# Order of copies, centring and parts in the first four blocks of an attention and FFN kernel

## What was changed

The second block of x is loaded in 4 pieces in place of 8. Four small constants are loaded after the last piece of x, in place of after the last piece of the first block. At the end of the second block the copy and squares of its first slot come before the centring of the third set's first half. In the third block the folds of that half come after parts 2 and 3, in place of 0 and 1. In the fourth block the second set runs 4 parts behind the first, in place of 1, the folds come after parts 5 and 6, in place of 2 and 3, and the fourth set's first half is centred before the last parts, in place of after them.

```diff
-    NPART = [8, 8, 8, 8]
+    NPART = [8, 4, 8, 8]
...
-    sp.wait(xt_landed[0][-1])
+    sp.wait(xt_landed[3][-1])
     t_sgn = l_const[2].start(sp, SGN, sgn_d.ap())
...
-        lag = 3 if b == 0 else 1
+        lag = {0: 3, 3: 4}.get(b, 1)
...
         for k in range(n):
             part(i0, k)
-            if b == 2 and k < 2:
-                for g in (2 * k, 2 * k + 1):
+            if b == 2 and 2 <= k < 4:
+                for g in (2 * k - 4, 2 * k - 3):
                     fold_w(("w", 2, 0), g, both(g))
-                if k == 1:
+                if k == 3:
                     raw_load(("w", 3, 0))
...
-            if b == 3 and 2 <= k < 4:
-                for g in (2 * k - 4, 2 * k - 3):
+            if b == 3 and 5 <= k < 7:
+                for g in (2 * k - 10, 2 * k - 9):
                     fold_w(("w", 2, 1), g, both(g))
-                if k == 3:
+                if k == 6:
                     raw_load(("w", 3, 1))
                     raw_load(("o", 0, 0))
                     raw_load(("o", 1, 0))
+        evacuate(i0)
+        square(i0)
         if b == 1:
             center(("w", 2, 0))
-        evacuate(i0)
-        square(i0)
+        if b == 3:
+            center(("w", 3, 0))
         for k in range(n - lag, n):
             part(i1, k)
         if b == 3:
-            center(("w", 3, 0))
             norm(i0)
             invert(i0)
```

## What the kernel has to compute

```python
x = x + layernorm(attn(layernorm(x), W_q, W_kv, W_o))     # x: 8 x 2048 x 2048
x = x + layernorm(ffn(layernorm(x), W, b, lora_A, lora_B, gate_w, gate_b))

def attn(x, W_q, W_kv, W_o):
    q  = (x @ W_q.T).reshape(B, S, 16, 128)
    kv = (x @ W_kv.T).reshape(B, S, 16, 128)
    qf, kvf = l2_normalize(fft(q)), l2_normalize(fft(kv))
    values = ifft(qf * cumsum(kvf, axis=1)).real
    return values.reshape(B, S, D) @ W_o.T
```

## Baseline

| | before |
|---|---|
| time, median of 3 runs | 1007.2 us (1006.26 to 1009.02) |
| time of the profiled execution | 1006.4 us |
| its span, slowest core | 1004.7 us |
| spans of the 8 cores | 1001.6 to 1004.7 us |
| granted TensorE clock | 0.996 to 0.998 |
| TensorE (PE) busy | 970.1 us (97%) |
| VectorE (DVE) busy | 591.5 us (59%) |
| ScalarE (ACT) busy | 340.1 us (34%) |
| PE's share of the chain that ended last | 95% |

### One profiled run, no edit

The page is one execution under the profiler, slowest core; times in us unless marked ns, Lnnn a source line. Parts: engine busy times, 40 slices in busy tenths (PEclk is TensorE's granted clock), DMA queues, the critical chain, the costliest instruction groups (busy, mean ns, idle before and its releaser), DMA issues.

```text
span 1004.7 us, 13984 instructions; the slowest of 8 cores (1001.6 to 1004.7 us)
## 1 busy us (share of the span) xinstructions
PE 970.1 (97%) x4989; PEld 467.9 (47%) x5089; DVE 591.5 (59%) x856; ACT 340.1 (34%) x570; POOL 62.0 (6%) x118
## 2 busy tenths in 40 slices
PE   3989999999999999999999999999999999999996
PEld 2444444444444444444444444444444444444443
DVE  3135755445554466545468777667766656656566
ACT  5145766766667745565330000000000000000001
POOL 8000000000000000000001000000000000000000
PEclk9999999999999999999999999999999999999998
DMA  9997555565566222211089988888696334243232
GB/s 130 158 167 118 85 84 105 105 109 88 86 118 105 64 43 42 43 23 21 1 286 180 172 160 160 146 147 155 132 158 194 96 94 126 64 127 98 91 105 84
DMA packets 67540, 112.23 MB, mean 112 GB/s; under 512 B 37392, under 2 KB 45840, under 8 KB 64912
## 3 DMA queue, kind: packets, MB, share of 16 engines
q0 software_dynamic: 16416, 51.42, 34.6%
q1 hardware_dynamic: 51056, 59.91, 20.6%
HBM read 120.79 MB, written 33.55 MB: 154 GB/s over the span
## 4 chain that ended last, share of the span: by engine, by line
PE 95%; DMA 2%; issue 1%; ACT 0%; POOL 0%; DVE 0%; DVEq 0%; ACTq 0%; POOLq 0%
PE PS L365 43%; PE PS L644 22%; PE PS L831 21%; PE PS L299 3%; DMA XT<-xt 2%; PE PS L783 2%; PE PS L838 1%; PE PS L323 1%; PE PS L404 1%; PE PS L879 0%; POOL WK L98 0%; POOL XT L98 0%; ACT WK L389 0%; ACT XT L911 0%; PE PS L814 0%
## 5 line engine op out<-in xcount | busy, mean ns | idle before, releaser
L365 PE MATMUL PS<-XT,WK 128*128 128x512 bf16 x1999 | 476.9, 379 | 6.0 <-ACT WK L389 2.7
L365 PEld LDWEIGHTS PS<-XT,WK 128*128 128x128 bf16 x2048 | 195.6, 98 | 220.3 <-issue 6.1
L644 PE MATMUL PS<-XT,VH 128*128 128x512 bf16 x1004 | 220.3, 379 | 1.1
L831 PE MATMUL PS<-WK,VH 128*128 128x512 bf16 x808 | 185.6, 379 | 0.6
L644 PEld LDWEIGHTS PS<-XT,VH 128*128 128x128 bf16 x1024 | 100.2, 98 | 120.8
L397 DVE TENSOR_TENSOR WK<-WK 128x1024 bf16<-128x1024 bf16 x60 | 41.5, 692 | 148.3 <-ACT WK L389 147.7
L831 PEld LDWEIGHTS PS<-WK,VH 128*128 128x128 bf16 x819 | 78.9, 98 | 91.0
L656 ACT ACTIVATE SM<-SM 128x1 f32<-128x1 f32 x48 | 14.2, 295 | 260.7 <-DVE SM L692 107.7
L281 ACT ACTIVATE WK<-PS 128x512 bf16<-128x512 f32 x116 | 68.0, 591 | 56.5 <-PE PS L299 55.1
L389 ACT ACTIVATE WK<-PS 128x1024 bf16<-128x1024 f32 x60 | 61.3, 1023 | 32.1 <-PE PS L365 28.5
L847 DVE TENSOR_TENSOR XT<-PS,XT 128x1024 f32<-128x1024 f32 x31 | 37.9, 1223 | 51.8 <-PE PS L814 47.9
(11 more groups left out here) (83 smaller groups left out, 622.9 us busy)
## 6 DMA issues: line engine op xcount, KB each, us to landing
out<-XT SPq DMA_DIRECT2D x15, 1024.0 KB, 5.4
WK<-wkv POOLq DMA_DIRECT2D x16, 512.0 KB, 6.4
WK<-wq POOLq DMA_DIRECT2D x16, 512.0 KB, 6.6
XT<-xt POOLq DMA_DIRECT2D x32, 256.0 KB, 37.5
WK<-wot POOLq DMA_DIRECT2D x16, 512.0 KB, 8.4
wos<-VH SPq DMA_DIRECT2D x32, 256.0 KB, 8.6
XT<-wos SPq DMA_DIRECT2D x4, 2048.0 KB, 9.5
WK<-x POOLq DMA_DIRECT2D x16, 512.0 KB, 8.3
```

Source lines behind the costliest of these rows:

```text
L365: return e.matmul(bank(bk + r), WF[s % 3][:, c * 256 + r * 128:c * 256 + (r + 1) * 128], XT[:, b * 8192 + c * 512:b * 8192 + (c + 1) * 512 ...
L644: return e.matmul(bank(bk), VH[:, c * 2048 + t * 128:c * 2048 + (t + 1) * 128], XT[:, nn * 8192 + c * 512:nn * 8192 + (c + 1) * 512], star ...
L831: pe.do(lambda e, c=c: e.matmul(bank(bk), VH[:, c * 2048 + t * 128:c * 2048 + (t + 1) * 128], wchunk(c, nn * 512, (nn + 1) * 512), start=( ...
```

## On the chip

The edit hardly moved the run time (-0.23%).

| | before | after |
|---|---|---|
| time, median of 10 runs | 1007.16 us (1006.26 to 1009.02) | 1004.91 us (1004.37 to 1005.84) |
| ratio of the times | | 0.9977, 95% interval 0.9967 to 0.9986 |
| time of the profiled execution | 1006.4 us | 1004.66 us |
| its span, slowest core | 1004.7 us (core 6) | 1003.0 us (core 1) |
| mean span of the 8 cores | 1003.4 us | 1002.1 us |

The kernel became faster by about 2.3 us, which is 0.23%. A gain given in us behind a ratio is one minus that ratio, times 1007.2 us.

What follows compares the result with a forecast made beforehand. TensorE was taken to bound the first 90 us, with the loads of x close behind. The terms -2.0 + 2.0 - 0.9 gave about -1 us, so 1006.2 us was predicted, between 1004.0 and 1008.4 us.

Steps and rivals of the forecast that it cites:

- the forecast class: Time of the whole kernel: within 0.3% of before, given a chance of 0.81.
- The second block in four parts costs nothing: Second block of x: loading it in four parts costs 0 us, since its pieces land ahead of TensorE.
- the first piece of the third block: Third block: its first piece of x, behind the raw data, is there at about 52.3 to 53.4 us.
- Copy in front of the centring, 2 us gained: Start of the third block: ScalarE copies before centring; TensorE's wait there is 2.7 us, and 2 us are gained.
- what remains: Third block, with the copy in front: the landing of x remains, its last piece at about 81.3 us.
- Later constants give perhaps 1 us: Loads before the third block: later constants bring its first piece of x perhaps 1 us sooner.
- In the fourth block it waits about 2 us for pieces 3 to 5: Fourth block: TensorE wants a piece every 0.87 us against the queue's 1.65 us, waits about 2 us.
- the 0.9 us wait for the norm goes: End of the fourth block: TensorE's 0.9 us wait for the norm goes, since four parts cover it.
- The sum: Whole kernel: -2.0 us at the copy, +2.0 for pieces of x, -0.9 for the norm, about -1 us.
- way to 1008.5 us: Later queue: fourth block waits 4 us, six parts instead of three follow the last piece; slower by over 0.3%: chance 0.06.

## Afterwards

### Why the prediction was nearly right in its time and wrong in its cause

The prediction said 1006.2 us (1004.0 to 1008.4), within 0.3% of before. Measured were 1004.91 us, a ratio of 0.9977 (0.9967 to 0.9986): inside the range and the forecast class, but the gain of 2.3 us is twice the 1 us forecast.

**The main cause is the load stream, which the prediction treated as a side matter.** With only the two edits of the loads, the second block of x in four pieces and the constants behind the last piece of x, and with centring still in front of the copy, the ratio was 0.9972 (0.996 to 0.9985), which is the whole gain, and the mean over the 8 cores of their spans fell by 1.8 us (1003.3 to 1001.5 us). The larger pieces alone gave 0.9977 (0.9966 to 0.9989). The mechanism: ScalarE waited for the raw data of the third set with a finished bank behind it. With the two edits alone its centring starts at 47.3 us in place of 50.3 us (means over the cores). Centring (2.1 us) and copy (1.0 us) then end before TensorE wants the bank. The wait for the copy, 1.1 us on the mean core and 2.7 us on the slowest, is 0 on all cores.

Copying first removes the same wait by itself, so the wait for the copy doesn't tell the two apart. What only the edits of the loads give is that no other wait takes its place.

**The step that failed: "The second block in four parts costs nothing", with later constants worth perhaps 1 us as the only gain from the loads.** The prediction looked only at whether TensorE would wait for a larger piece. It left out what larger pieces do to the queue and to the order. It put the first piece of the third block at 52.3 to 53.4 us, less perhaps 1 us; on the core that it read, core 6, that piece landed at 53.3 us before and at 50.6 us after. The whole program has 576 packets fewer for the same 112.23 MB (66,964 in place of 67,540), and the larger pieces alone start ScalarE's centring 1.4 us sooner. Parts of 8 matmuls also end the block's first slot 16 matmuls ahead of the block's end in place of 8, so 3.5 us in place of 1.7 us are there for copy and squares. With eight pieces put back into the changed kernel the last piece of x landed 0.7 us later, TensorE waited 0.4 us for a norm on each core, and the ratio was 0.998 (0.997 to 0.9989).

The traces say which of the two counts where. With the larger pieces alone the copy stands right behind the centring on all 8 cores, with the slot already done, so there the gain at the copy is the sooner landing. In the changed kernel, where the copy goes first, the longer cover is what keeps the 0.4 us wait for the norm away.

**"Copy in front of the centring, 2 us gained": not the main cause.** That order and the later folds alone gave 0.9991 (0.9982 to 1.0), 0.9 us. They do remove the wait for the copy, but on 7 cores a wait of 0.45 us for a norm takes its place, and on core 6 waits of 1.6 us for pieces of x; the latter is the landing of x that the prediction named as what remains. On top of the sooner loads there is no wait for the copy left for them to remove, and the kernel with both kinds of edits is not faster than the one with the loads alone.

**"Later constants give perhaps 1 us": about right.** With the constants early again, the changed kernel kept 1.5 us of its 2.3 us (0.9985, 0.9976 to 0.9994), and the raw data landed 0.8 us later (49.2 in place of 48.4 us, means). In the kernel before, with four pieces already in, moving the constants started the centring 1.6 us sooner (48.9 to 47.3 us) and took 0.6 us off the mean core's span. The constants are 68 KB. On core 6 before they were issued at 32.5 to 34.7 us and the last of them had landed at 47.3 us, while the stream ran towards the raw data that mattered; after, they are issued from 78.2 us on, and the first of them that TensorE uses is used at 101.8 us. The Trainium skill, page "DMA: Bandwidth & Descriptors", section "Queues, rings and completion order", says that each DMA engine takes turns between its queues, one packet at a time. The trace agrees as far as it goes: from 30 to 52 us the constants' queue held 3.9% of the engines beside the loads of x, but the order of single packets isn't shown.

**"In the fourth block it waits about 2 us for pieces 3 to 5" and "the 0.9 us wait for the norm goes": both right in kind.** On core 6 the waits for pieces of x after 24 us were 2.0 us, as forecast, though partly by luck: TensorE came there earlier than assumed, and so did the pieces. On the mean core they were 1.2 us (0 to 2.0 us). The norm's 0.9 us went. With the fourth block as before, the changed kernel measured 0.9971 (0.996 to 0.9982), so this part of the change brings nothing that can be measured.

**The sum.** It was -2.0 us at the copy, +2.0 us for pieces of x and -0.9 us at the norm. On core 6, from which it was worked out, the three are -2.7, +1.6 and -0.9 us, which is -2.0 us: the whole wait for the copy went, since x landed sooner, and the 0.4 us that core 6 had already waited for x was left out of the sum. On the mean core they are -1.1, +1.0 and -0.9 us, which is -1.0 us. So a sum from one core hit the mean core by chance, while the time follows the slowest. The prediction's way to 1008.5 us has the same flaw of bookkeeping: its stated 4 us in place of 2 us gives 1008.3 us.

The traced waits don't explain all of the time. Before and loads alone differ by 1.8 us at the first copy of the output weights (102.95 to 101.15 us, means), where their waits differ by 1.2 us. 0.3 us of this is already there at the first matmul on x (21.56 to 21.22 us), where nothing differs in what is ahead of it; that much is scatter between executions. The rest stays open.

### What to carry to other kernels

When an engine waits for data with finished work queued behind it, there are two repairs: reorder the queue, or bring the data sooner. Test the second by itself, since a small load issued just ahead of the critical one, or a load cut into many pieces, can hold it up by more than the reordering saves: here the mean core gained 0.3 us from the reordering alone and 1.2 us from the larger pieces alone. The size of a piece sets three things at once: when the consumer may start, how many packets the queue needs, and how much other work lies between the end of one slot and the end of the next.

A wait taken away is worth only what the next condition behind it allows: here a wait of 0.45 us for a norm took the place of the wait for the copy. And a longer lag between two streams of work on the same pieces buys cover at the end with a faster demand for pieces at the start.

When the metric is the slowest of several cores, work the sum out for each of them. A wait that depends on when data land differs from core to core, and to remove it also narrows the spread: here the mean core gained 1.3 us and the slowest 2.6 us.

### What was not expected of the hardware

Four constants of 68 KB together delayed the raw data of the third set by 0.8 us in one pair of kernels and 1.6 us in another (means of one execution each), where 68 KB at the 160 GB/s of the stream would be 0.4 us. They are 576 packets in the window shown, as against 1,200 packets for 3.48 MB of the stream beside them. Their share of the engines' time, 3.9% of 22 us or 0.9 us, is nearer to the delay than their bytes are.

A piece of 512 KB took as many packets as one of 256 KB: the trace's packets have 1,024 of 2 KB fewer, 512 of 4 KB more and 64 of 4 bytes fewer, 576 fewer in all, which is 144 for each of the four loads saved.

The same stage of the same kernel also differs between cores by more than most edits here: before, ScalarE had the raw data between 49.1 and 51.8 us, and the wait for the copy was 0 to 2.7 us. It also differs between executions: in the profiled executions of three kernels that have both edits of the loads, the raw data landed at 47.2, 47.7 and 48.4 us (means over the cores).
